# Folding the row maxima of the last attention block into one deeper product, with a new slot plan

**Trace summary.** How to read it: one execution, slowest core, us unless ns; L and a number is a source line. 1 busy time by engine, 2 the same in 40 slices (tenths; PEclk the granted TensorE clock), 3 DMA queues, 4 the chain that set the end, 5 groups by cost and what they waited for, 6 DMA issues and landing times.

```text
span 680.8 us, 14868 instructions
## 1 busy us (share of the span) xinstructions
PE 579.8 (85%) x5160; PEld 391.8 (58%) x5160; DVE 520.5 (76%) x1156; ACT 411.2 (60%) x842; POOL 435.8 (64%) x464
## 2 busy tenths in 40 slices
PE   0177558999889999988899999999999889978886
PEld 0056436655556665545566666566667667655665
DVE  6875997768998577899877867998768767773664
ACT  3677365454456645435584776475857677849683
POOL 5768698547585534568574677575848667749542
PEclk9988888999999999999999999999999999987899
DMA  6464213332112313231213133233211332321100
GB/s 218 142 196 138 78 57 97 78 109 68 70 32 72 110 35 108 74 120 45 75 52 105 49 95 91 69 89 90 83 44 53 83 96 60 101 64 45 40 10 25
DMA packets 61371, 55.58 MB, mean 82 GB/s; under 512 B 8512, under 2 KB 49472, under 8 KB 61296
## 3 DMA queue, kind: packets, MB, share of 16 engines
q1 hardware_dynamic: 61296, 54.63, 27.0%
HBM read 48.11 MB, written 6.48 MB: 80 GB/s over the span
## 4 chain that ended last, share of the span: by engine, by line
PE 47%; DVE 21%; POOL 12%; issue 10%; ACT 6%; DMA 2%; SPq 1%; POOLq 0%; DVEq 0%; ACTq 0%
PE gate_ps L1157 13%; PE up_ps L1157 11%; POOL pr_lo L654 5%; PE y_ps L1178 4%; PE y_ps L1180 4%; PE y_ps L1179 4%; PE av_ps L1263 3%; DVE gate_ps L896 2%; PE score_ps L1217 2%; POOL h_lo L619 2%; DVE mx L944 2%; PE score_ps L1237 2%; DVE now L1074 2%; DVE th L903 2%; DVE hb L915 2%
## 5 line engine op out<-in xcount | busy, mean ns | idle before, releaser
L654 POOL TENSOR_TENSOR pr_lo<-pr,pr_hi 128x512 f16<-128x512 f32 x120 | 142.7, 1195 | 51.2 <-ACT pr_hi L781 48.6
L619 POOL TENSOR_TENSOR h_lo<-hb,h_hi 128x512 f16<-128x512 f32 (+1 forms) x125 | 126.9, 1016 | 66.1 <-ACT h_hi L730 65.8
L722 ACT ACTIVATE th<-gate_ps 128x512 f32<-128x512 f32 (+1 forms) x125 | 63.5, 508 | 123.7 <-PE gate_ps L1157 116.9
L1178 PE MATMUL y_ps<-w_hi,h_hi 128*128 128x256 f16 x400 | 110.2, 275 | 7.4 <-POOL h_lo L619 7.2
L1180 PE MATMUL y_ps<-w_hi,h_lo 128*128 128x256 f16 x400 | 110.2, 276 | 0.0
L1179 PE MATMUL y_ps<-w_lo,h_hi 128*128 128x256 f16 x400 | 110.1, 275 | 0.0
L1157 PE MATMUL gate_ps<-xT_hi,w_hi 128*128 128x512 f16 (+1 forms) x250 | 85.8, 343 | 16.8 <-DVE th L903 16.6
L944 DVE TENSOR_REDUCE mx<-score_ps 128x2 f32<-128x512 f32 x112 | 76.9, 686 | 26.6 <-PE score_ps L1217 25.7
L896 DVE SCALAR_TENSOR_TENSOR gate_ps<-th,gate_ps 128x512 f32<-128x512 f32 (+1 forms) x110 | 63.7, 579 | 41.3 <-ACT th L722 40.9
L776 ACT ACTIVATE pr<-score_ps 128x512 f32<-128x512 f32 x128 | 75.2, 588 | 25.1 <-PE score_ps L1237 17.8
L1157 PE MATMUL up_ps<-xT_hi,w_hi 128*128 128x512 f16 (+1 forms) x250 | 86.0, 344 | 1.7 <-DVE hb L915 1.5
(11 more groups left out here) (181 smaller groups left out, 1345.2 us busy)
## 6 DMA issues: line engine op xcount, KB each, us to landing
cb<-c_scratch SPq DMA_DIRECT2D x24, 256.0 KB, 3.4
qz<-experts SPq DMA_DIRECT2D x13, 384.0 KB, 3.9
arena<-experts SPq DMA_DIRECT2D x12, 384.0 KB, 3.7
cb<-c_scratch SPq DMA_DIRECT2D x28, 128.0 KB, 3.2
ks<-k_scratch SPq DMA_DIRECT2D x96, 32.0 KB, 1.9
qz<-q_scratch SPq DMA_DIRECT2D x96, 32.0 KB, 1.9
cb<-c_scratch SPq DMA_DIRECT2D x12, 224.0 KB, 3.0
cb<-c_scratch SPq DMA_DIRECT2D x12, 192.0 KB, 2.7
```

Of the source, the lines that this page charges most:

```text
L619: nc.gpsimd.tensor_tensor(h_lo[t % (LAG + 1)][:, 0:tok], hb[t % 2][:, 0:tok], h_hi[t % (LAG + 1)][:, 0:tok], ALU.subtract).then_inc(h_lo_r ...
L654: nc.gpsimd.tensor_tensor(pr_lo[(8 * m + e) % 3][:, :], pr[e % 2][:, :], pr_hi[e % 4][:, :], ALU.subtract).then_inc(pr_lo_ready, 1)
L1178: nc.tensor.matmul(dst, rows_hi, w_hi[:, 2, j, :], start=(j == 0 and b % 2 == 0), stop=False, skip_group_check=True)
```

**Timings so far.**

| | us |
|---|---|
| median of 3 runs | 686.52 |
| lowest, highest | 683.15, 687.58 |
| the profiled execution | 682.57 |
| its span | 680.8 |
| TensorE busy (matmul) | 579.8 (85%) |
| VectorE busy | 520.5 (76%) |
| GpSimd busy | 435.8 (64%) |
| ScalarE busy | 411.2 (60%) |

**Computes.**

```python
def _L1_xattn_ref(q, k, v):
    bs, width, T = q.shape
    S = k.shape[-1]
    ch = width // N_HEADS                      # 128 // 8 = 16
    qh = q.reshape(bs * N_HEADS, ch, T)
    kh = k.reshape(bs * N_HEADS, ch, S)
    vh = v.reshape(bs * N_HEADS, ch, S)
    scale = 1.0 / math.sqrt(ch)
    attn = jnp.einsum('bct,bcs->bts', qh * scale, kh * scale)
    attn = jax.nn.softmax(attn, axis=-1)
    out = jnp.einsum('bts,bcs->bct', attn, vh)
    return out.reshape(bs, width, T)
...
x = x + _L0_xattn_ref(16, 128, 256, L0_xattn_w, L0_xattn_u, _layernorm(x, axis=-1), ctx_2048)
x = x + _L0_ffn_ref(_layernorm(x, axis=-1), L0_ffn_gate_w, L0_ffn_w13, L0_ffn_w2, L0_ffn_sw13, L0_ffn_sw2)
x = x + _L1_xattn_ref(_layernorm(x, axis=-1), ctx_2048, ctx_2048)
x = x + _L1_ffn_ref(_layernorm(x, axis=-1), L1_ffn_weight, L1_ffn_scale)
```

**Change tried.** For batches 14 and 15 the maxima are written into the xn buffer at columns 96 to 103 and copied to 104 to 111, so that their transposes land on partitions 96 to 111, once in `misc_ps` and once in `y_ps[1]`. ScalarE writes them, scaled by a per-partition mask, to 16 rows of the query tile's first half, VectorE to the second half; a selector `pick` is written into the same 16 rows of the key tile, and one product of 112 rows per half tile replaces the three. `pick` and `late_shift` are no longer in `arena`. Beside this, many of the slot tables and constants have other values.

```diff
--- before.py
+++ after.py
@@ -62,13 +62,13 @@
                 x2_turn=x2_turn, gate=gate, soft=gate + 3, top=top, rest=top + 1, chosen=top + 2, scaled=top + 3, route=route)
 
 
-WKV_PLAN = wkv_plan(0, (9, 24), (12, 25), 48, (59, 63), 66, 69, 74)
-WKV_FIRST = wkv_plan(0, (9, 11), (13, 16), 39, (48, 50), 52, 56, 60)
+WKV_PLAN = wkv_plan(0, (9, 24), (12, 25), 48, (60, 63), 66, 69, 74)
+WKV_FIRST = wkv_plan(0, (10, 11), (13, 16), 40, (48, 49), 52, 56, 61)
 
 FIRST_SLOT = -59
 WKV_SLOTS = (FIRST_SLOT, 5, 80, 155, 230)
 
-ATTN_SLOTS = (83, 99, 158, 174, 194, 210, 234, 250, 268, 291, 308, 327, 348, 359, 382, 393)
+ATTN_SLOTS = (83, 99, 158, 174, 194, 210, 234, 250, 267, 291, 308, 327, 348, 359, 382, 393)
 FIRST_LATE, FIRST_LAST = STARTS[-2], STARTS[-1]
 
 
@@ -90,17 +90,18 @@
                 v_split=v_split)
 
 
-PLAN = plan_of(8, 2.0, 1, 5, 1.5, 4, 4, 1, 4, 11, 11)
-LATE_PLAN = plan_of(8, 1.5, 1, 8, 1.5, 4, 2, 1, 5, 7, 8)
-LAST_PLAN = plan_of(11, 1.0, 1, 2, 1.25, 3, 2, 6, 8, 5, 15)
+PLAN = plan_of(8, 2.0, 1, 5, 1.5, 4, 4, 1, 4, 11, 8)
+LATE_PLAN = plan_of(8, 1.5, 1, 8, 1.5, 4, 2, 1, 6, 7, 8)
+LAST_PLAN = plan_of(11, 1.0, 2, 2, 1.0, 3, 1, 7, 8, 4, 17)
 PLAN_END = 6
-K_LOAD, K_HIGH, K_LOW, K_OUT, K_IN = -22, -12, -11, -7, -4
+K_LOAD, K_HIGH, K_LOW, K_OUT, K_IN = -22, -17, -10, -9, -3
 SHIFT_UNIT = 512.0
 STAGES = 7
 LOAD_LAG = 4
-SPLIT_SLOTS = (-27, -24, -21, -19, -18, -17, -12, -9, -4, -2, 7, 11, 12, 13, 17, 25, 35, 37, 40, 43, 46, 48, 49, 50, 56)
+SPLIT_SLOTS = (-25, -23, -22, -19, -18, -17, -12, -9, -7, -4, 8, 10, 11, 13, 17, 25, 34, 37, 41, 43, 47, 49, 50, 51, 59)
 CLEAR_SLOTS = (61, 66, 71, 76)
 FILL, FILL_SLOT = 2, SLOTS * BLOCKS + 3 * LAG + 2
+LATE_ROWS = 16
 PICK_SLOT = 79
 
 
@@ -108,8 +109,8 @@
 
     return [j for j in range(TILES) if SPLIT_SLOTS[j] == slot]
 
-MOE_FIRST = dict(pe=(0, 1, 2), dve=(1, 2), act=(0, 1, 2), pool=(0, 2))
-X_LEAD = 12
+MOE_FIRST = dict(pe=(0, 1, 2), dve=(1, 2), act=(0,), pool=(0,))
+X_LEAD = 23
 
 
 def wkv_plan_of(n):
@@ -250,9 +251,9 @@
         arena = sb("arena", [P, 10 * FEAT])
         kn = [arena[:, (4 + i) * FEAT:(5 + i) * FEAT] for i in range(2)]
         vb = [arena[:, (8 + i) * FEAT:(9 + i) * FEAT].rearrange("p (h t) -> p h t", h=HALF) for i in range(2)]
-        pick = arena[:, 0:2 * FEAT].bitcast(F16).rearrange("k (h t) -> k h t", h=HEADS)
-        late_shift = [arena[:, 2 * FEAT + i * P:2 * FEAT + (i + 1) * P].bitcast(F16) for i in range(BATCH - FIRST_LAST)]
         eye_sb = sb("eye_sb", [P, P])
+        pick = sb("pick", [P, PAIRS])
+        pick_half = sb("pick_half", [P, HALF])
         wu = sb("wu", [P, HALF, 2])
         ffn_sb = sb("ffn_sb", [P, HALF, FEAT])
         ffn_s = sb("ffn_s", [P, FEAT])
@@ -432,6 +433,10 @@
         q_out = [sem(f"q_out{i}") for i in range(QK)]
         qz_in = [sem(f"qz_in{i}") for i in range(QK)]
         pick_set = sem("pick_set")
+        pick_ready = sem("pick_ready")
+        turn_again = sem("turn_again")
+        mx_twice = sem("mx_twice")
+        late_set = sem("late_set")
         shift_out = sem("shift_out")
         shift_in = sem("shift_in")
         score_written = sem("score_written")
@@ -456,6 +461,8 @@
         N_CONSTS = 2
         N_SET = 15
 
+        late = slice(STACK, STACK + LATE_ROWS)
+        mx_late = [xn[:, i, 0:HALF * late.stop].rearrange("p (t h) -> p t h", t=HALF) for i in range(BATCH - FIRST_LAST)]
         block = ctx.enter_context(nc.Block())
 
         @block.sync
@@ -736,16 +743,16 @@
                     act.wait_ge(w_scaled, j + 1)
                     nc.scalar.activation(w_hi[:, :, j, :], stage[j % STAGES].rearrange("p (g f) -> p g f", g=3),
                                          ACT.Copy).then_inc(w_hi_ready, 1)
-                if slot == PICK_SLOT:
-                    act.wait_ge(w_lo_ready, TILES)
-                    nc.scalar.activation(pick, eye_sb[:, 0:HEADS].unsqueeze(2).to_broadcast([P, HEADS, P]), ACT.Copy,
-                                         scale=SHIFT_UNIT).then_inc(pick_set, 1)
-                    nc.scalar.activation(arena[:, 2 * FEAT:3 * FEAT], eye_sb[:, 0:1].to_broadcast([P, FEAT]), ACT.Copy,
-                                         scale=0.0).then_inc(pick_set, 1)
 
             def attention(m, a):
                 plan = attn_plan(m)
                 xb = res_all[:, m, :]
+                if m >= FIRST_LAST and a == 0:
+                    act.wait_ge(pick_set, 1)
+                    act.wait_ge(score_written, score_no[("exp", m - QK, 7)])
+                    act.wait_ge(ks_in[m % QK], 96 * (m // QK))
+                    nc.scalar.activation(ks[m % QK][late, :, :], pick[late, :].unsqueeze(2).to_broadcast([LATE_ROWS, PAIRS, FEAT]), ACT.Copy,
+                                         scale=SHIFT_UNIT).then_inc(pick_ready, 1)
                 if a == K_HIGH:
                     act.wait_ge(kn_in[m % 2], 16 * (m // 2 + 1))
                     if m >= 2:
@@ -761,10 +768,12 @@
                     act.wait_ge(misc_written, misc_no[("shift", m)])
                     if 1 <= m < FIRST_LAST:
                         act.wait_ge(shift_out, 16 * m)
-                    if m == FIRST_LAST:
+                    if m < FIRST_LAST:
+                        nc.scalar.activation(shift[:, :], misc_ps[0:HEADS, 0:FEAT], ACT.Copy, scale=-1.0 / SHIFT_UNIT).then_inc(misc_read, 1)
+                    else:
                         act.wait_ge(pick_set, 2)
-                    dst = shift[:, :] if m < FIRST_LAST else late_shift[m - FIRST_LAST][0:HEADS, :]
-                    nc.scalar.activation(dst, misc_ps[0:HEADS, 0:FEAT], ACT.Copy, scale=-1.0 / SHIFT_UNIT).then_inc(misc_read, 1)
+                        nc.scalar.activation(qz[m % QK][late, :, 0:FEAT], misc_ps[late, 0:FEAT].unsqueeze(1).to_broadcast([LATE_ROWS, PAIRS, FEAT]),
+                                             ACT.Identity, scale=pick_half[late, 0:1]).then_inc(misc_read, 1)
                 if a in plan["exps"]:
                     e = plan["exps"].index(a)
                     no = score_no[("exp", m, e)]
@@ -933,6 +942,12 @@
                 xb = res_all[:, m, :]
                 if a == 0:
                     norm_stats([xb], [stats3[:, :]], [mv3[:, :]], (ve3[:, :], mv3[:, 1:2]), var3_ready)
+                if m == FIRST_LAST and a == K_HIGH:
+                    nc.vector.tensor_tensor(pick[late, :], eye_sb[late, STACK:STACK + PAIRS], eye_sb[late, STACK + HEADS + PAIRS:STACK + 2 * HEADS],
+                                            ALU.add).then_inc(pick_set, 1)
+                    link(nc.vector.tensor_reduce(pick_half[late, :], eye_sb[late, STACK:STACK + LATE_ROWS].rearrange("q (a h) -> q a h", a=HALF),
+                                                 AX_X, ALU.add))
+                    nc.vector.tensor_scalar(pick_half[late, :], pick_half[late, :], -1.0 / SHIFT_UNIT, None, ALU.mult).then_inc(pick_set, 1)
                 if a == 1:
                     shift_mean(rstd3_ready, m + 1, [nmean3[:, :]], [mv3[:, 0:1]], [rstd3[:, :]], nmean3_ready)
                 if a in plan["maxima"]:
@@ -940,9 +955,25 @@
                     p, tt = v // 2, v % 2
                     no = score_no[("max", m, v)]
                     dve.wait_ge(score_written, no)
-                    dst = mx[m % 2][:, tt, :].rearrange("q (a p) -> q a p", a=2)[:, :, p]
+                    if m < FIRST_LAST:
+                        rows = mx[m % 2][:, tt, :]
+                    else:
+                        rows = mx_late[m - FIRST_LAST][:, tt, STACK:STACK + HEADS]
+                        if v == 0:
+                            dve.wait_ge(misc_written, misc_no[("x2", BLOCKS - 1, 1)])
+                    dst = rows.rearrange("q (a p) -> q a p", a=2)[:, :, p]
                     nc.vector.tensor_reduce(dst, score_ps[score_bank[("max", m, v)]][:, :].rearrange("q (a k) -> q a k", a=2), AX_X,
                                             ALU.max).then_inc(max_read, 1)
+                if a == plan["maxima"][-1] and m >= FIRST_LAST:
+                    both = mx_late[m - FIRST_LAST]
+                    dve.wait_ge(max_read, 8 * (m + 1))
+                    nc.vector.tensor_scalar(both[:, :, STACK + HEADS:STACK + LATE_ROWS], both[:, :, STACK:STACK + HEADS], 1.0, None,
+                                            ALU.mult).then_inc(mx_twice, 1)
+                if a == plan["shift"] and m >= FIRST_LAST:
+                    dve.wait_ge(turn_again, m - FIRST_LAST + 1)
+                    nc.vector.tensor_scalar(qz[m % QK][late, :, FEAT:2 * FEAT],
+                                            y_ps[1][late, 0:FEAT].unsqueeze(1).to_broadcast([LATE_ROWS, PAIRS, FEAT]), pick_half[late, 1:2], None,
+                                            ALU.mult).then_inc(late_set, 1)
                 if a - 1 in plan["exps"] and low_on_vector(8 * m + plan["exps"].index(a - 1)):
                     e = plan["exps"].index(a - 1)
                     dve.wait_ge(pr_hi_ready, 8 * m + e + 1)
@@ -1220,26 +1251,34 @@
                 if a == plan["shift"]:
```

(32 more changed lines are left out.)

**Estimate beforehand.** TensorE bounds the middle, but not alone the last stretch, where ScalarE is busy too. Gains of 1 and 0.5 us against 1.7 us cost sum to nearly zero; 1.5 us allowed for reordering gave 685 us, range 677 to 692.

**Effect.** Run time stayed within half a per cent, up by 0.40%.

| | before | after |
|---|---|---|
| median of 20 runs, us | 684.08 | 687.12 |
| lowest to highest, us | 680.46 to 687.58 | 685.06 to 688.68 |
| the profiled execution: time, span | 682.57, 680.8 | 688.33, 686.5 |
| mean granted clock in it | 0.976 | 0.962 |

The ratio is 1.0040 with a 95% interval of 1.0029 to 1.0050: slower by about 3 us, 0.4%. The two profiled executions lie 5.7 us apart, more than the medians, because the one of before is near the low end of its times and the one of after near the high end of its own.

The account below looks back on a forecast made before the run.

Parts of the forecast that it names:

- the selector's copies run while others are waited for: Writing the selector, about 1 us per copy, was taken as hidden behind other waits and counted as no cost.
- the chain from the last maxima: Batches 14 and 15: larger eviction 0.6 us, doubling and two more transposes 0.5; exposed for last batch, half before: 1.7 us cost.
- the gain on TensorE: Last stretch: dropping 32 small matmuls gives TensorE back some 3.5 us, of which 1 us was counted on the path.
- The strongest way to the other side: Earlier value splits and key copies block ScalarE, thinner tail work lowers the clock: 692 us; slower by over 1% had chance 0.14.
- The gain allowed for the tables: Changed instruction order elsewhere, shifts mostly of one to three slots: 1.5 us gain, mostly in the first 120 us and the tail.
- a last plan that ends a slot earlier: End of the kernel: the last plan finishing one slot sooner was counted as 0.5 us back.

**Why the prediction was wrong.**

The prediction gave 685 us, 1.5 us less than the 686.5 us of the three runs that it had of the kernel before, with a range of 677 to 692; measured were 687.1 against 684.1 us (1.0029 to 1.0050 times). The time lay in the range, but that is no merit of the mechanism: the change cost 0.4% where a small gain was forecast.

**The main cause.** The fold (one product of 112 rows in place of three, with its selector and its copies of the maxima) swaps TensorE work that had been nearly free for ScalarE and VectorE work that is on the path. With the old slot tables kept, the fold alone cost 1.07% (7.3 us). The new tables alone, with the three old products, gained 0.18% (1.2 us). On the new tables the fold thus costs 0.58%, 4.0 us, uncertain by about 1.4, where the prediction's terms gave it 0.7 us (1.7 on the chain from the maxima, less 1 on TensorE); the tables give back 1.2 us and suit it better. Taking away the work around the new product (nearly all of the selector's write, the greater part of the maxima's write, the doubling, the second transposes, the masks) and leaving the product brought the time to 0.9979 of before, level with the tables alone (0.9982).

**The step that failed first: "the selector's copies run while others are waited for".** They did not, and the prediction put them at nothing. The selector marks, in the 16 new rows of the key tile, which rows belong to each pair of heads. ScalarE wrote it, 16 x 1024, in 1.05 us twice, with no idle time in front. In the trace of the fold with the old tables the first write put what followed it about 1.2 us later, the second 0.4 us. With the selector's write cut to 16 x 16, the changed kernel was 1.6 us faster, uncertain by about 1.1. No row of single instructions stood behind that step: the groups that the prediction had of ScalarE began at 636 us, and these writes come at 616 and 630 us, where ScalarE works through the exponentials of earlier batches. The one row of that stretch had ScalarE busy for 21.50 of 30 us, which does not say whether an instruction added there waits or is waited for. The ScalarE page of the Trainium skill (ScalarE: Activation LUTs, What ACT_TABLE_LOAD costs) states about 186 ns plus 0.833 ns for each element along the free axis, 1.04 us for 1024, and 93 ns more for a per-partition scale; the trace agrees, with 1.05 us for this write and 1.11 us for the scaled one. Few partitions do not make a write short.

**The step that was mis-sized: the chain from the last maxima.** 1.7 us were counted for both batches, for a larger write of the maxima, their doubling and two more transposes. From the end of the last maxima to the first exponential, the traces of before and after give 2.9 and 3.9 us for batch 14 and 2.5 and 4.7 us for batch 15, 3.2 us more in all. Not all of that is the fold's. With the new tables and the old products the two took 2.3 and 4.1 us, so that the fold added 1.6 and 0.6 us, 2.2 us in all; with the old tables it added 2.0 and 1.4 us. The rest of batch 15's growth is the new plan, which puts two slots instead of one between the last maxima and their transposes: these began 0.14 us behind the last maxima before, and 1.45 and 1.43 us behind them on the new tables, without and with the fold. The kernel before, batch 15, in the timeline (start, us, engine, line):

```profile
652.55 0.68 DVE L944 TENSOR_REDUCE mx<-up_ps 128x2 f32<-128x512 f32 x1
...
653.37 0.38 PE L1224 MATMUL misc_ps<-eye_sb,mx 128*8 128x128 f32 x2 [0.55 <-DVE mx L944]
...
653.87 0.36 ACT L767 ACTIVATE arena<-misc_ps 8x256 f16<-8x256 f32 x1
...
655.14 0.38 PE L1237 MATMUL score_ps<-qz,ks 96*128 96x512 f16 x1
...
655.77 0.60 ACT L776 ACTIVATE pr<-score_ps 128x512 f32<-128x512 f32 x1 [1.55 <-PE score_ps L1241]
```

and the changed kernel:

```profile
653.75 0.68 DVE L965 TENSOR_REDUCE xn<-up_ps 128x2 f32<-128x512 f32 x1
...
654.31 1.16 POOL L661 TENSOR_TENSOR pr_lo<-pr,pr_hi 128x512 f16<-128x512 f32 x1
654.46 1.04 DVE L970 TENSOR_SCALAR xn<-xn 128x16 f32<-128x16 f32 x1
...
655.86 0.65 PE L1266 MATMUL misc_ps<-eye_sb,xn 128*112 128x128 f32 x2
...
656.31 0.64 PE L1266 MATMUL y_ps<-eye_sb,xn 128*112 128x128 f32 x2
...
656.55 1.11 ACT L775 ACTIVATE qz<-misc_ps,pick_half 16x1024 f16<-16x1024 f32 x1 [1.93 <-PE misc_ps L1266]
...
656.98 1.29 DVE L974 TENSOR_SCALAR qz<-y_ps,pick_half 16x1024 f16<-16x1024 f32 x1 [0.89 <-PE y_ps L1266]
...
658.53 0.59 PE L1280 MATMUL score_ps<-qz,ks 112*128 112x512 f16 x1 [0.41 <-DVE qz L974]
...
659.15 0.60 ACT L785 ACTIVATE pr<-score_ps 128x512 f32<-128x512 f32 x1 [1.49 <-PE score_ps L1280]
```

Before, 8 x 256 leave the bank in 0.36 us. After, VectorE's write starts 0.43 us behind ScalarE's, takes 1.29 us, and it is what the product at 658.53 waits for. The prediction sized ScalarE's write rightly (1.0 us estimated, 1.1 measured) and left out VectorE's, which is longer and ends last. Cutting both writes to a quarter gave 1.3 us back, uncertain by about 1.2.

**The step of which nothing was seen: the gain on TensorE.** The prediction took 3.5 us off TensorE and counted 1 us of it on the path. With only the product changed, the time was 0.9979 of before against 0.9982 with three products: 0.2 us, no gain that can be seen, though the runs, uncertain by about 1.5 us, do not exclude 1 us. What ended the waits there was the chain of the maxima and of the exponentials, and the one product comes no sooner than its operands.

**The strongest way to the other side**, as the prediction named it, was that earlier splits of the values and key copies block ScalarE in its order and that the clock falls with a thinner tail. ScalarE was blocked in its order, but by the selector's writes; the tables that move the splits and copies gained time. The clock did fall: the granted clock of TensorE was 0.74 from 655 to 668 us where it had been 1.00, and between 600 and 680 us it stood at its lower level (1.2 of 2.4 GHz) for about 31 us where it had been 13.5. Most of that came with the tables, 24 us with the old products, one execution each. Products put back in the place of the dropped ones changed the time by 0.07%, with the other new work and without it, which is within the runs' uncertainty: the fold's cost is not the clock's.

**What held.** The gain allowed for the tables, 1.5 us, was about right (1.2 us). It came early, as said: with the tables alone the trace was 3.1 us ahead at 120 us and 4.0 at the last expert tile. The other place that the prediction named for it, the tail, was wrong: there that execution lost 6.1 us, so that nothing is seen of the 0.5 us that it counted besides for a last plan that ends a slot earlier. One piece of the early gain, in the timeline of the kernel before, where a GpSimd subtraction for a weight tile starts 0.14 us ahead of a multiplication on VectorE:

```profile
80.70 1.64 POOL L625 TENSOR_TENSOR w_lo<-arena,w_hi 128x768 f16<-128x768 f32 x1 [1.30 <-ACT w_hi L737]
...
80.84 2.05 DVE L1078 TENSOR_TENSOR take_v<-take_v,now 128x512 f32<-128x512 f32 x1
...
82.82 0.41 DVE L896 SCALAR_TENSOR_TENSOR gate_ps<-th,gate_ps 128x256 f32<-128x256 f32 x1
```

With the new tables alone another, shorter GpSimd instruction stands there, and a subtraction for a weight tile comes later:

```profile
79.91 1.17 POOL L682 TENSOR_TENSOR take<-kT,top 128x512 f32<-128x512 f32 x1
...
80.72 0.91 DVE L1078 TENSOR_TENSOR take_v<-take_v,now 128x512 f32<-128x512 f32 x1
...
81.55 0.42 DVE L896 SCALAR_TENSOR_TENSOR gate_ps<-th,gate_ps 128x256 f32<-128x256 f32 x1
...
83.49 1.89 POOL L625 TENSOR_TENSOR w_lo<-qz,w_hi 128x768 f16<-128x768 f32 x1
```

The multiplication took 2.05 us in the first and 0.91 us in the second, and in both it ended 0.55 us behind the GpSimd instruction that had started ahead of it (82.34 and 81.08 us). VectorE's next work came 1.3 us earlier. The SBUF page of the Trainium skill (SBUF — State Buffer, Who interferes with whom) states that a VectorE instruction with two SBUF inputs contends with a GpSimd instruction that reads SBUF; the two durations agree with it. No run moved this one slot alone, so this cause is read from the traces and not shown.

What stays open is where the selector's 1.6 us come back, since no trace shows it, and how the 2 us that are left when both writes are short divide among the doubling, the second transposes, VectorE's remaining write and the masks; they were taken away together.

**What to carry to other kernels.**

Before trading TensorE products for preparing writes, look at who waits for whom in that stretch: here products behind a chain of ScalarE and VectorE steps were nearly free, and an instruction on those engines was not, even on 16 partitions. Cost such a write by its elements along the free axis, cost every engine's half of it, and look at the idle time in front of the very place in the order where it will stand, not at the stage's sum of waits. When a change comes with new tables, time the two apart: here they had opposite signs.

**What the runs showed of the hardware that was not expected.**

The doubling on VectorE, which copies the maxima of 128 x 16 elements to a second set of columns, took 1.04 us in the lines above and ended at 655.50 us, with the GpSimd subtraction that had started 0.15 us ahead of it (654.31 to 655.47 us). For batch 14 the same instruction, with no GpSimd instruction beside it, took 0.17 us. All six traces that have the doubling show this pair: 0.17 us alone, and beside the subtraction an end 0.02 to 0.04 us behind the subtraction's own. With the fold on the old tables the doubling started 0.36 us behind the subtraction and took 0.82 us. A small VectorE instruction can thus last until the GpSimd instruction beside it ends. In the changed kernel this cost batch 15 little: the products that TensorE had ahead of the transposes waited for the same subtraction.

In the chain that ended last, TensorE's filling products near the end, issued only to keep it busy, took, before,

```profile
667.73 1.11 PE y_ps L1340 x10
...
669.05 0.66 PE y_ps L1340 x6
```

and after the change

```profile
672.09 1.85 PE y_ps L1379 x10
...
674.37 1.28 PE y_ps L1379 x6
```

The 16 products that nobody reads cost 1.4 us more in that execution: the granted clock was 1.00 until 672 us and 0.57, mostly the lower level, from 672 to 676 us, after TensorE had been busy for 0.09 us of the microsecond from 670 to 671. They stand in TensorE's order ahead of the last transposes, so there they are on the path. Of the other profiled executions of this study seven show the same, at 2.8 to 3.0 us for the 16 products, among them the one with the new tables and the old products; the one with the new product alone and the dropped columns put back took 1.8 us, as before, and its median was no lower for it. It is one part of what sets the profiled executions further apart than the medians; how often the kernel before does the same in other executions is not recorded.
